# A Perceiver layer on one core: context given in both layouts with a factor per key, dense attention merged into the loop over pairs, FFN as a last phase

### What does this kernel compute?

```python
x = x + xattn(layernorm(x), ctx_768, ...)
x = x + attn(layernorm(x), ...)
x = x + ffn(layernorm(x), ...)

# xattn: one head; x1 has 512 columns, x2 has 384, E is 512
x1 = layernorm(modality1, ln1_g, ln1_b)
x2 = layernorm(modality2, ln2_g, ln2_b)
q, k, v = x1 @ Wq + bq, x2 @ Wk + bk, x2 @ Wv + bv
attn = softmax(einsum('bqe,bke->bqk', q, k) * E ** -0.5)
out = einsum('bqk,bke->bqe', attn, v) @ Wo + bo

# attn: 16 heads of 32, 64 positions
scores = clip(einsum('bhid,bhjd->bhij', q, k) / sqrt(32), -1e5, 1e5)
scores = scores + einsum('bhid,ijd->bhij', q, rel_emb[i - j + 511])
attn = softmax(scores); attn = attn / (attn.sum(-1) + 1e-8)
out = concat_heads(attn @ v) @ Wo + bo

# ffn: 512 -> 2048 -> 512, weights rounded to -1, 0, 1 by their mean magnitude
h = gelu(einsum('bsd,fd->bsf', x, ternary(W1)) + b1)
out = einsum('bsf,df->bsd', h, ternary(W2)) + b2
```

### Which lines change?

The host hands over the context twice, once with keys on partitions (`nat`, for the weighted sum) and once with channels on partitions (`kt`, for the scores), and the weights in the layouts that the products read. The context is not normalised: the mean is taken out of the folded weights, the scores of a key are multiplied by that key's 1/standard deviation (`rb`, spread over the rows by small products, `key_factors`), and the probabilities are multiplied by it again ahead of the weighted sum. There is one loop of ten steps: step n does cross attention of pair n, the projections and softmax of tile n-1 and the output of the dense attention of tile n-2. The FFN follows it, in two halves of 512 rows and 16 blocks of 128 hidden columns.

```diff
...
-            def turn(p, j):
-                b, m, g = p % 2, P if j < FT else TAIL, j // 2
-                if p == 0 and j == 0:
-                    pe.wait_ge(s["yT_out"], NT)
-                for u in range(2):
-                    i = 2 * (NJ * p + j) + u
-                    if i == 2:
-                        pe.wait_ge(s["cq_sums"], NT)
-                    if j % 2 and u:
-                        pe.wait_ge(s["key_normed_v"], (NB - 1) * p + g + 1)
-                    else:
-                        pe.wait_ge(s["key_normed"], POOL_NORMS * p + 3 * g + 2 * (j % 2) + u + 1)
-                    at_least(pe, s["turned_copied"], i - 2)
-                    for c in range(KC):
-                        ins = pe.transpose(tbank[i % 3][:, c * P:c * P + m], raw[b][0:m, u, j, c * P:(c + 1) * P], ident_f[0:m, 0:m])
-                    ins.then_inc(s["key_turned"], 1)
...
-            def norm(p, j, u):
-                b, i, m = p % 2, stat_at(u, j), P if j < FT else TAIL
-                pool.tensor_scalar(raw[b][0:m, u, j, :], raw[b][0:m, u, j, :], negmu[b][0:m, i:i + 1], rs[b][0:m, i:i + 1],
-                                   ALU.add, ALU.mult).then_inc(s["key_normed"], 1)
...
-            def evacuate(p, j):
-                c, m = NCH * p + j // CH, P if j < FT else TAIL
-                if c == 1:
-                    act.wait_ge(s["cq_sums"], NT)
-                at_least(act, s["chunk_scored"], c - 1)
-                for u in range(2):
-                    i = 2 * (NJ * p + j) + u
-                    act.wait_ge(s["key_turned"], i + 1)
-                    act.copy(xT[c % 2][:, u, :, (j % CH) * P:(j % CH) * P + m],
-                             tbank[i % 3][:, 0:KC * P].rearrange("p (c k) -> p c k", c=KC)[:, :, 0:m]).then_inc(s["turned_copied"], 1)
...
-            def turn_w(t, place):
-                if not isinstance(t, int) or t > 1:
-                    return
-                for g in TURN_AT[t].get(place, []):
-                    i, half = g // 2, g % 2
-                    pe.wait_ge(s["ternary_done"], i + 1)
-                    at_least(pe, s["turned_w_taken"], g)
-                    for b in range(8):
-                        at = (b % 4) * D + (2 * half + b // 4) * P if i < NW // 2 else (8 * half + b) * P
-                        ins = pe.transpose(u_ps[:, b * P // 2:(b + 1) * P // 2].bitcast(F16), wter[i % 3][:, at:at + P], ident_h[:, :])
-                    ins.then_inc(s["turned_w_ps"], 1)
...
+            def rstd(p, half):
+                sl = slice(0, 16) if half == 0 else slice(16, NI)
+                pool.wait_ge(s["var_ready"], 2 * p + half + 1)
+                at_least(pool, s["rb_ps"], 4 * (p - 1))
+                pool.tensor_tensor(rs[p % 2][:, sl], ve[:, sl], minus_half[:, 0:sl.stop - sl.start], ALU.pow).then_inc(s["rs_ready"], 1)
+            def p_scale(p):
+                for i, sl in enumerate(PARTS):
+                    pool.wait_ge(s["exp_done"], 3 * p + i + 1)
+                    pool.tensor_tensor(sc[:, sl], sc[:, sl], rb[:, sl], ALU.mult).then_inc(s["p_scaled"], 1)
...
+            def rb_out(p):
+                for g in range(4):
+                    act.wait_ge(s["rb_ps"], 4 * p + g + 1)
+                    src = W[g][:, :] if g < 3 else U[:, DC:DC + TAIL]
+                    act.copy(rb[:, chunk(g)], src).then_inc(s["rb_taken"], 1)
+            def exps(p):
+                act.wait_ge(s["exp_bias_ready"], p + 1)
+                for i, sl in enumerate(PARTS):
+                    act.activation(sc[:, sl], sc[:, sl], ACT.Exp, bias=sm(EB), scale=1.0, accum_out=sm(ZS + i)).then_inc(s["exp_done"], 1)
...
+            def key_factors(p):
+                pe.wait_ge(s["rs_ready"], 2 * p + 2)
+                for g in range(4):
+                    n, m = (4, P) if g < 3 else (1, TAIL)
+                    if g == 0:
+                        at_least(pe, s["xattn_taken"], p)
+                    if g < 2:
+                        at_least(pe, s["probs_taken"], 2 * (p - 2) + g + 1 if p >= 2 else 0)
+                    if g == 2:
+                        at_least(pe, s["yT_taken"], p)
+                        pe.wait_ge(s["a_ready"], 4 * (p + 1))
+                    if g == 3:
+                        at_least(pe, s["rb_taken"], 4 * p)
+                        at_least(pe, s["context_scaled"], p)
+                    for i in range(n):
+                        j = 4 * g + i
+                        for u in range(2):
+                            dst = W[g][u * L:(u + 1) * L, i * P:(i + 1) * P] if g < 3 else U[u * L:(u + 1) * L, DC:DC + TAIL]
+                            one = rs[p % 2][0:m, 2 * j + u:2 * j + u + 1].to_broadcast([m, L])
+                            ins = pe.matmul(dst, one, ident_f[0:m, 0:m], start=True, stop=True)
+                    ins.then_inc(s["rb_ps"], 1)
...
+            def scores(p, ch):
+                n = CW if ch < NCH else TAIL
+                if ch == 0:
+                    pe.wait_ge(s["a_ready"], 4 * (p + 1))
+                    at_least(pe, s["clip_done"], p - 1)
+                    at_least(pe, s["chunk_scaled"], 4 * p)
+                    if p == 0:
+                        pe.wait_ge(s["xvo_taken"], KC + 1)
+                if ch < NCH:
+                    i = NCH * p + ch
+                    pe.wait_ge(kt_loaded[i % 2], 16 * (i // 2 + 1))
+                    x = kt[i % 2]
...
+                    pe.wait_ge(s["kt_tail_loaded"], 16 * (p + 1))
+                    x = kt_tail
                 for c in range(KC):
                     for u in range(2):
+                        ins = pe.matmul(S[ch][u * L:(u + 1) * L, 0:n], a_sb[:, c, u * L:(u + 1) * L], x[:, u, c, :], start=(c == 0), stop=(c == KC - 1))
...
+            def step(n):
+                p, t, r = stages(n)
+                if p is not None:
+                    key_factors(p)
+                    scores(p, 0)
+                    scores(p, 1)
+                if n == NT:
                     small_sums()
+                if t is not None:
+                    q_or_k(t, n, W[0], awq, "q_ps")
+                if p is not None:
+                    scores(p, 2)
+                    scores(p, 3)
+                if t is not None:
+                    q_or_k(t, n, W[1], awk, "k_ps")
+                if r is not None:
+                    if n == NT:
+                        pe.wait_ge(s["small_step"], 7)
+                    att_values(r, n)
+                if t is not None:
+                    relative(t, n)
+                if p is not None:
+                    turn_probs(p, 0)
+                    turn_probs(p, 1)
+                    weighted(p, 0)
+                    turn_probs(p, 2)
+                    weighted(p, 1)
+                if t is not None:
+                    att_scores(t)
+                if p is not None:
+                    turn_probs(p, 3)
+                    weighted(p, 2)
+                    weighted(p, 3)
+                if t is not None:
                     values(t)
+                if p is not None and p + 1 < NT:
+                    x_turn(p + 1)
+                if r is not None:
+                    att_o(r, n)
+                if p is not None:
+                    turn_context(p)
+                    xattn_o(p)
+                    if p + 1 < NT:
+                        a_rows(p + 1)
+                if r is not None:
+                    z_turn(r)
+                if t is not None:
+                    att_turn(t, n)
+                if p is not None:
+                    y_turn(p)
+            for n in range(LAST):
+                step(n)
...
+            def hidden(i):
+                h, f = i // KF, i % KF
+                if f == 0:
+                    pe.wait_ge(s["z_low_ready"], NT if h else NT)
+                if h == 0:
+                    pe.wait_ge(s["ternary_done"], 2 * f + 2)
+                at_least(pe, s["gelu_done"], i - 2)
+                if i == 2:
+                    pe.wait_ge(s["values_taken"], 2 * NT)
+                k = 0
+                for c in range(KD):
+                    for z in range(2):
+                        ins = pe.matmul(W[i % 3][:, :], wf16[:, f, 0, c * P:(c + 1) * P], zt[:, 4 * h:4 * h + 4, z, c, :], start=(k == 0),
+                                        stop=(k == 2 * KD - 1))
+                        k += 1
+                ins.then_inc(s["hidden_ps"], 1)
+            def ffn_out(i):
+                h, f = i // KF, i % KF
+                pe.wait_ge(s["gelu_low"], i + 1)
+                for q in range(4):
+                    if f == 0:
+                        at_least(pe, s["out_ready"], 4 * (h - 1) + q + 1)
+                    for z, g in enumerate((gh, gl)):
+                        ins = pe.matmul(S[q], g[i % 3][:, q * P:(q + 1) * P], wf16[:, f, 1, :], start=(f == 0 and z == 0),
+                                        stop=(f == KF - 1 and z == 1))
+                    if f == KF - 1:
+                        ins.then_inc(s["ffn_out_ps"], 1)
```

(295 more changed lines are left out.)

1562 lines of the change are left out of this document (568 added, 994 removed).

### What did one profiled run look like?

The page is one execution under the profiler, slowest core; times in us unless marked ns, Lnnn a source line. Parts: engine busy times, 40 slices in busy tenths (PEclk is TensorE's granted clock), DMA queues, the critical chain, the costliest instruction groups (busy, mean ns, idle before and its releaser), DMA issues.

```text
span 691.2 us, 14075 instructions
## 1 busy us (share of the span) xinstructions
PE 624.0 (90%) x5560; PEld 403.0 (58%) x5560; DVE 413.6 (60%) x1013; ACT 284.2 (41%) x667; POOL 199.7 (29%) x261
## 2 busy tenths in 40 slices
PE   4999998999999999999585979999999999899778
PEld 3665745555555555554274748586776758595535
DVE  3954638687776868661476957273645638281732
ACT  3112425466655655543024545253342515251512
POOL 1221636585676667560420010010101010000110
PEclk9899999999999999999887979999999999999989
DMA  8527018555576654570543230302112030303000
GB/s 311 204 106 275 12 39 300 183 155 190 170 245 235 213 182 149 184 255 1 213 161 92 105 110 2 93 16 78 33 60 49 1 108 1 93 18 92 17 16 17
DMA packets 45974, 82.69 MB, mean 120 GB/s; under 512 B 19858, under 2 KB 21204, under 8 KB 43860
## 3 DMA queue, kind: packets, MB, share of 16 engines
q1 hardware_dynamic: 45908, 81.79, 35.5%
HBM read 71.29 MB, written 10.49 MB: 118 GB/s over the span
## 4 chain that ended last, share of the span: by engine, by line
PE 75%; DVE 10%; issue 6%; ACT 4%; POOL 4%; DMA 1%; SPq 1%; DVEq 0%; POOLq 0%; ACTq 0%
PE s_ps L863 9%; PE u_ps L887 9%; PE u_ps L1012 6%; PE bank L845 5%; PE bank L1036 5%; PE bank L985 4%; PE bank L1064 4%; PE max_ps L1036 4%; PE max_ps L985 4%; PE bank L959 3%; PE s_ps L845 3%; DVE area L1142 2%; PE s_ps L753 2%; POOL area L473 2%; PE s_ps L786 2%
## 5 line engine op out<-in xcount | busy, mean ns | idle before, releaser
L473 POOL TENSOR_SCALAR area<-area 128x384 f32<-128x384 f32 (+1 forms) x160 | 105.6, 672 | 9.9 <-POOL area L466 9.9
L1142 DVE BATCH_NORM_STATS2 area<-area 128x6 f32<-128x384 f32 (+1 forms) x208 | 104.2, 543 | 0.0
L488 POOL TENSOR_TENSOR area<-area,minus_half 128x1 f32<-128x1 f32 x16 | 8.8, 550 | 298.8 <-DVE area L1333 298.8
L582 ACT COPY area<-bank 128x384 f32<-128x384 f32 (+1 forms) x139 | 61.8, 476 | 68.9 <-PE bank L845 68.2
L466 POOL TENSOR_TENSOR area<-area,minus_half 128x4 f32<-128x4 f32 (+1 forms) x56 | 58.7, 1049 | 106.2 <-DVE area L1151 105.6
L887 PE MATMUL u_ps<-area,yT_all 128*64 128x384 f32 (+1 forms) x416 | 78.6, 499 | 0.0
L845 PE MATMUL bank<-ident_f,area 128*128 128x128 f32 (+1 forms) x417 | 66.0, 281 | 4.9 <-DVE area L1220 1.5
L863 PE MATMUL s_ps<-area 128*64 128x512 f32 x288 | 66.0, 593 | 0.0
L845 PEld LDWEIGHTS bank<-ident_f,area 128*128 128x128 f32 (+1 forms) x417 | 46.1, 143 | 31.8 <-issue 15.0
L1012 PE MATMUL u_ps<-area 128*128 128x512 f16 x256 | 60.7, 387 | 0.0
L1226 DVE TENSOR_REDUCE area<-s_ps 128x1 f32<-128x512 f32 x24 | 16.6, 692 | 73.3 <-PE s_ps L863 73.3
(11 more groups left out here) (191 smaller groups left out, 1099.0 us busy)
## 6 DMA issues: line engine op xcount, KB each, us to landing
area<-in_ctx_dram SPq DMA_DIRECT2D x96, 384.0 KB, 3.9
area<-in_L_ffn_W_dram SPq DMA_DIRECT2D x16, 1024.0 KB, 6.9
skew<-area SPq DMA_DIRECT2D x8, 1024.0 KB, 3.8
area<-skew SPq DMA_DIRECT2D x16, 256.0 KB, 4.2
x_sb<-in_x_dram SPq DMA_DIRECT2D x8, 256.0 KB, 5.3
out_dram<-area SPq DMA_DIRECT2D x8, 256.0 KB, 2.3
area<-in_ctx_dram SPq DMA_DIRECT2D x16, 97.5 KB
area<-in_L_xattn_Wq_dram SPq DMA_DIRECT2D x1, 1024.0 KB, 7.1
```

The lines of the kernel that those rows point to most:

```text
L473: pool.tensor_scalar(raw[b][0:m, u, j, :], raw[b][0:m, u, j, :], negmu[b][0:m, i:i + 1], rs[b][0:m, i:i + 1], ALU.add, ALU.mult).then_inc( ...
L582: act.copy(xT[c % 2][:, u, :, (j % CH) * P:(j % CH) * P + m], tbank[i % 3][:, 0:KC * P].rearrange("p (c k) -> p c k", c=KC)[:, :, 0:m]).th ...
L1142: dve.bn_stats(st[b][0:m, stat_at(u, j), :], raw[b][0:m, u, j, :]).then_inc(s["key_stats_done"], 1)
```

### What were the times without the change?

| | |
|---|---|
| median of 2 runs | 698.62 us (693.23 to 704.0) |
| the profiled execution | 692.96 us, span 691.2 us |
| TensorE matmul busy | 624.0 us (90%) |
| VectorE busy | 413.6 us (60%) |
| ScalarE busy | 284.2 us (41%) |
| GpSimd busy | 199.7 us (29%) |
| chain that ended last | PE 75%, DVE 10%, issue 6%, ACT 4%, POOL 4% |

### Did it help?

New time over old: 1.098, so slower.

The changed kernel takes 765.71 us (median), the kernel before 698.23 us beside it: a ratio of 1.098, 95% interval 1.095 to 1.101. The change makes the layer 9.8% slower.

A forecast was written before the change was run, and what follows sets the result against it. The prediction took the serial order inside a merged step as the bound: setup 54, first step 38, seven 65 us steps 455, last two dense steps 44, FFN 119, last store 6, summing to 716 us. It predicted 715 us, between 655 and 755.

The forecast's parts named there:

- TensorE sets the pace before: In the kernel before, TensorE is busy 38.1 of 40 us in the dense loop; the pair loop looks the same.
- Transposes gone, 99 us: On TensorE, the 624 turns of context tiles, 0.158 us each, go away: 99 us.
- factors 29 us in their place: On TensorE, small products that spread each key's factor replace the turns: estimate 3.6 us a pair, 29 us in all.
- TensorE would end some 80 us earlier by work alone: Over the whole kernel, counting only TensorE's work and not the order inside a step, it ends some 80 us earlier.
- A step is a sum of two parts: In a merged step, TensorE's 32 us up to the dense scores and VectorE's 33 us add to 65 us.
- TensorE idles in the tail: At a merged step's end TensorE idles, as the next key factors need statistics VectorE takes only behind the clip.
- The second part: VectorE's part of a step: statistics 13 us, six passes 7.3, small steps, LayerNorms and GpSimd powers about 13: 33 us.
- TensorE's part up to the dense scores, 32 us: Step's first part: factors 3.6, scores 8.2, q and k 7.6, weighted sum 6, small products 5, copy wait 2 us.
- The rest of the sum: Outside and across steps: setup 54, first step 38, seven steps 455, last two 44, FFN 119, last store 6 us.
- The other side: In the merged steps, VectorE's tail hides under TensorE's work, so TensorE's own 50 us set the step: about 610 us.

### Why was the prediction wrong, and what it had right?

**The result and its main cause.** The change made the kernel 9.8% slower, 765.7 us against 698.2 us, although it takes about 100 us of transposes off TensorE. The forecast was 715 us: the way was right, but it was 50 us too low. The main cause is where the next pair's key statistics stand: VectorE takes them between and behind the passes of the dense softmax, the power on GpSimd follows, and TensorE begins each step with the key factors that need it (small products that spread each key's 1/standard deviation). So a step is one serial loop of 71.3 us, in which TensorE is busy for 51 to 54 us. Shown by a run: with the statistics moved ahead of the softmax (read from the pair in place, so with another pair's factors, but the same amount of work) the kernel took 674.7 us, 91 us less, and 0.963 of the time of the kernel before, measured beside it. 70 us of this was TensorE's idle time, and 24 us its busy time, for the same products at a mean granted clock of 0.926 instead of 0.869. With two chunks of scores moved ahead of the factors it took 714.3 us, 51 us less, with all work the same. If TensorE's work or the transfers had set the step, neither edit would have paid this much.

**"TensorE sets the pace before."** Right: 38.1 us busy of 40 in the dense loop. There the FFN of an older tile, about 15 us of products a tile that need nothing of the newer ones (123.1 us in all), stood beside the softmax of a newer one. The merged step has the pair's attention as its filling, and that stands in the same loop as what it should hide. What the FFN would do inside the merged steps was not tried.

**"Transposes gone, 99 us; factors 29 us in their place; TensorE would end some 80 us earlier by work alone."** The turns were 101.9 us: the 66.0 us of the row for `bank` among the costliest groups of before, and 35.9 us of this one, which is not on the page:

```profile
L845 PE MATMUL s_ps<-ident_f,area 128*128 128x128 f32 (+1 forms) x207 | 35.9, 284 | 1.0
```

The sum does not come out as it stands: 99 less 29 is 70. The turns of the ternary weights, 12.2 us before, go as well, but were not named. TensorE's busy time fell by 36 us with the change, and by 60 us with the statistics moved ahead as well. The factors measured 42 us instead of 29, at a granted clock of 0.54 behind TensorE's idle tail: 5.2 us a step, and 2.8 us at 1.00 where scores ran just before. The Trainium skill (TensorE: Matmul & The Clock Gate, Part 1) says that the array's clock follows how busy TensorE has lately been, between 1.2 and 2.4 GHz. The traces agree: 0.54, nearly the lower level, and 1.00, the upper one, for the same products.

**"A step is a sum of two parts; TensorE idles in the tail."** The two parts were TensorE's work up to the dense scores, 32 us, and VectorE's work from the clip of these scores on, 33 us. Right, and it gave the direction. The second part was well sized: in the step traced from 317.94 to 389.02 us, what follows the relative scores' return, from their sum to the finished statistics and powers, measured 29.2 us (359.83 to 389.02), and the forecast of 33 us less the clip and the first four statistics, 3.2 us, is 29.8 us.

**"TensorE's part up to the dense scores, 32 us."** This is the step that failed. In the same traced step the dense scores were done at 350.8 us, 32.8 us into the step as forecast, but did not come last. The relative scores did: they go out to DRAM and back, and this trip was not in the sum. The copies are done 25.3 us into the step; then 2.5 us until SyncE issues the store, 8.1 us for the store, 6.0 us for the load with its issue. The sum with them starts at 41.9 us; from the dense scores alone, with 1.2 us for the clip and 1.9 us for four statistics, it could by estimate have started at about 36 us. That is 6 us a step, and the six full steps together came out 38 us longer than forecast. The last dense scores and the clip:

```profile
349.85 0.91 PE L766 MATMUL s_ps<-area 32*64 32x64 f32 x64
...
353.91 1.23 DVE L1095 TENSOR_SCALAR area<-s_ps 128x1024 f32<-128x1024 f32 x1 [8.14 <-DMA skew<-area]
```

The second line shows that the store holds up the clip too, which waits for it by the program. In the kernel before, the same store took 3.8 us (median) and the load 4.2 us, and the trip was hidden: in one dense step the load was issued at 519.94 us and the sum began at 536.43 us. Here the store runs beside two loads of the next pair's context, 768 KB each. With the relative scores issued ahead of all these loads the store took 3.9 us and the kernel 744.3 us, but only 3.7 us a step came off, since the statistics then waited for their context, 22.3 us in all instead of 5.1.

**The rest of the sum.** Setup 51 us (forecast 54), first step 53 us (38), the six full steps 38 us more than forecast, last steps 114 us (109), FFN and store 118 us (125). Together 48 us of span over the 716 us of the sum. The first step was set too short: in it TensorE waits 4.1 us for the third chunk of keys and VectorE 5.1 us for context, while four weights of 1 MB, issued at 57.3 us, take 12.4 us to land. How much of the 15 us that explains was not tried, and the cause of this part stays open.

**The other side, "VectorE's tail hides under TensorE's work; TensorE's own 50 us a step, 610 us".** It did not come. With the statistics moved out of the tail a step took 57.5 us, and TensorE was busy for 48.3 us of a stretch of 55.7 us in it; the trip of the relative scores still stood in its chain. So most of the tail can be hidden, but not in the order that the change uses.

The Trainium skill (Perfetto Trace Analysis, Identifying Performance Opportunities) notes that a gap that repeats can mean that SBUF has no room for the next tile. That fits only in part. The context with keys on partitions has one buffer, so the next pair's statistics can only be taken once this pair's tiles are weighted. But in the last 13 us of the traced step, in which TensorE is busy for 3.1 us, the DMA share is 0.07, and VectorE waits for context only in the first step, 5.1 us: there the order of VectorE's work sets the time. The run with the statistics ahead got around both by reading the pair in place; a second buffer was not tried.

### What carries over to other kernels?

When two loops are merged so that one fills the other's gaps, write down the loop that goes from a step's first product around to the next step's first product, over all engines and transfers; its length is the step, however little work any one engine has. An operation that opens a step should need nothing that ends the step before, and work that is ready, here the scores and in the kernel before the FFN, belongs in front of it. A trip through DRAM in such a loop is to be priced with the transfers that run beside it.

### What was not expected of the hardware?

- The store of 1 MB and the load back took 8.0 and 5.1 us (medians) beside the context loads, and 3.9 and 4.9 us when issued ahead of them; before the change 3.8 and 4.2 us. Only the store gained by being first.
- The granted clock of a short idle tail reaches into the next step: 54 instructions of the factors took 5.2 us at 0.54 and 2.8 us at 1.00. Where two chunks of scores were put ahead of the factors, a step fell by 7.1 us, and about 1.4 us of this was TensorE's shorter busy time.
- The power on GpSimd took 0.55 us for 1, 1.98 us for 10 and 2.92 us for 16 columns of 128 partitions; all three stand on the chain of the traced step.
